# GpSimd's rope order with q first, and a normalise stage written out batch by batch

## The chip, the core and the metric

The kernel runs on one core of one Trainium2 chip. The metric is the device time of one execution in microseconds (us). TensorE does the matmuls (PE in the profile; PEld is its weight load), VectorE (DVE), ScalarE (ACT) and GpSimd (POOL) the elementwise work, and SyncE (SP) issues the DMAs. SBUF is the on-chip memory with 128 partitions, PSUM the eight banks into which TensorE writes.

## The reference

The program is a pre-norm transformer layer on x of shape (8, 512, 512): an attention with 16 heads of 128 and three branches, then an expert layer on the top 128 rows of each batch.

```
x = x + attention(layernorm(x))          # per batch b and head h:
    q, k = rope(z @ Wq), rope(z @ Wk);  v = z @ Wv
    g = sigmoid(z @ Wg)                  # three gates per head and row
    o = g_cmp * o_cmp + g_slc * o_slc + g_swa * o_swa
x = x + experts(layernorm(x))            # not touched by the change
rope(t) = concat(t1*cos - t2*sin, t1*sin + t2*cos)
```

The gate of the compressed branch is masked for the first 64 rows, which have no whole block before them. All eight blocks of 64 rows are selected, so the selected branch is plain causal attention.

## The kernel before

Three stages follow one another, each a block in which every engine has its own instruction list and the engines meet only at semaphores. Each matmul operand is split into a high part in fp32r (written by ScalarE) and the low rest (a subtraction on VectorE or GpSimd), and every product is made of three matmuls: high x high, high x low, low x high.

**normalise** (L141) prepares z = layernorm(x), transposed and split, for all 8 batches, and the gates. Per batch of 4 tiles of 128 rows VectorE takes the statistics (`bn_stats`, `bn_aggr`, ve), ScalarE the square root, VectorE the reciprocal and five small instructions on 128x4 (one Newton step for 1/sqrt and the negative mean times it), ScalarE scales four tiles into z, TensorE transposes them into four PSUM banks, ScalarE copies the banks to xt_hi, VectorE makes xt_lo, and TensorE projects the gates (12 matmuls). ScalarE applies the sigmoid, TensorE turns the result, and VectorE puts it into its place and masks it. The batches run in a software pipeline with a hardware loop over pairs, two input buffers, and z in a buffer of its own.

**attend** (L303) goes through 128 units, one for each head h and batch b, u = 8h + b. Its `steps` give each engine a body for a round: project unit u, score unit u - 1, and finish unit u - 2. For u, TensorE projects q, k and v of one head (L479, 12 matmuls each); ScalarE copies each out of PSUM (L563: s_full for q and k, vt for v). For the rope SP swaps the two halves of s_full over two DMAs into s_swap (L396, L397). GpSimd multiplies by the cosine (`turn_cos`, L440), multiplies the swapped half by the sine (L445) and adds (L448, both in `turn_sin`), and after ScalarE's high split (L574) makes the low one (`low`, L452). ScalarE's order in a round is: copies of q and k, the splits of the transposed probabilities, high split of q, the exponentials of row tiles 3 and 2, high split of k, the exponentials of tiles 1 and 0, copy of v (vt), output copy o_sb, v_hi. TensorE may start the projection of the next unit's k only when vt of the unit before has been copied (`pe.wait_ge(evacuated[2], u)`).

In the last round of a head GpSimd and ScalarE also split the three weight tiles of the next head (`weights.low`, L138). In the round after it SP stores an output and then loads the weights of the head after that:

```
body(first, B - 1, True, True, True)
body(second, 0, True, True, True)      # swaps of unit 8h, then the output store
if not (isinstance(h, int) and h == H - 1):
    weights.load(sp, h + 1)            # three DMAs of 256 KB
with sp.Fori(1, B - 1) as b:           # swaps of unit 8h + 1, ...
```

The third stage (project_and_route, with the experts) is the same in both kernels.

## Time and profile before

| | |
|---|---|
| median of 3 runs | 2588.76 us (2585.17 to 2589.17) |
| the profiled execution's own time | 2585.8 us |
| its span, first to last instruction | 2584.0 us |
| granted TensorE clock, mean | 0.98 |
| TensorE busy | 2453.7 us (95%) |
| VectorE busy | 1843.8 us (71%) |
| GpSimd busy | 1590.1 us (62%) |
| ScalarE busy | 1412.9 us (55%) |

Busy is the time in which an instruction of the engine runs; an engine that is not busy waits for a semaphore. The granted clock is 1.00 at 2.4 GHz and falls towards 0.5 in a stretch in which TensorE ran at 1.2 GHz.

### The profile page before, as it was taken

To read this page: it belongs to the slowest core of one execution; us is meant where nothing else is said; L and a number is where in the kernel's file an instruction comes from. 1 tells how busy PE (TensorE), PEld (TensorE's weight loads), DVE (VectorE), ACT (ScalarE), POOL (GpSimd) and SP (SyncE) were. 2 spreads that over 40 slices of the span, in tenths; PEclk is the share of its full clock that TensorE was granted. 3 is DMA by queue.
4 is the path that set the end of the run, shared out by engine and by line. 5 is a ranking of instruction groups with operands and counts; after the bars stand their busy time and mean duration, and the time that the engine had idled before them with its cause. 6 is when DMAs were issued, how large, how long until landed. Compare 5 with 4: busy or idle time off the path is not lost. (4 is left out here: it accounts for less than half of the span.)

```text
span 2584.0 us, 48592 instructions
## 1 busy us (share of the span) xinstructions
PE 2453.7 (95%) x12944; PEld 2082.9 (81%) x12944; DVE 1843.8 (71%) x5891; ACT 1412.9 (55%) x3810; POOL 1590.1 (62%) x1177
## 2 busy tenths in 40 slices
PE   5799999999999999999999999999996999999998
PEld 4688888888888888888888888888885888887776
DVE  6378888787787888778788878778883566566134
ACT  6466666666665666566666666656663222222442
POOL 0367777777777777677777767777762343343442
PEclk9899999999999999999999999999998999999999
DMA  3222222221212121222222222121215343342366
GB/s 119 65 53 66 61 61 61 61 73 49 71 50 72 50 73 53 69 61 61 61 61 64 57 64 70 50 70 50 61 53 178 118 143 125 119 146 70 103 179 208
DMA packets 145629, 211.74 MB, mean 82 GB/s; under 512 B 14912, under 2 KB 56128, under 8 KB 144576
## 3 DMA queue, kind: packets, MB, share of 16 engines
q1 hardware_dynamic: 145600, 211.37, 27.6%
q8 instruction: 16, 0.26, 0.0%
q14 instruction: 13, 0.11, 0.0%
HBM read 93.87 MB, written 50.33 MB: 56 GB/s over the span
## 5 line engine op out<-in xcount | busy, mean ns | idle before, releaser
L479 PE MATMUL bank<-xt_hi,w_hi 128*128 (+1 forms) x1536 | 630.4, 410 | 43.8 <-ACT vt L563 40.0
L479 PE MATMUL bank<-xt_hi,w_lo 128*128 (+1 forms) x1536 | 607.6, 396 | 0.0
L479 PE MATMUL bank<-xt_lo,w_hi 128*128 (+1 forms) x1536 | 605.3, 394 | 0.0
L440 POOL TENSOR_TENSOR cosed<-s_full,rope 128x512 f32<-128x512 f32 x256 | 329.8, 1291 | 371.1 <-ACT s_full L563 369.5
L479 PEld LDWEIGHTS bank<-xt_hi,w_hi 128*128 128x128 f32 x1536 | 293.1, 191 | 108.9 <-ACT vt L563 46.7
L641 DVE TENSOR_REDUCE shift<-bank 128x1 f32<-128x512 f32 (+3 forms) x512 | 247.9, 484 | 158.7 <-PE bank L508 158.7
L448 POOL TENSOR_TENSOR s_full<-cosed,s_swap 128x512 f32<-128x512 f32 x256 | 331.2, 1294 | 36.7
L445 POOL TENSOR_TENSOR s_swap<-s_swap,rope 128x512 f32<-128x512 f32 x256 | 329.4, 1287 | 39.2 <-DMA s_swap<-s_full 39.2
L479 PEld LDWEIGHTS bank<-xt_hi,w_lo 128*128 128x128 f32 x1536 | 292.4, 190 | 66.6
L479 PEld LDWEIGHTS bank<-xt_lo,w_hi 128*128 128x128 f32 x1536 | 293.9, 191 | 52.7
L452 POOL TENSOR_TENSOR qk_lo<-s_full,qk_hi 128x512 fp32r<-128x512 f32 x256 | 324.8, 1291 | 0.3 <-ACT qk_hi L574 0.3
L579 ACT ACTIVATE pt_hi<-bank 128x384 fp32r<-128x384 f32 (+1 forms) x384 | 174.6, 528 | 250.2 <-PE bank L521 250.2
L791 POOL TENSOR_TENSOR o_lo<-o_raw,o_hi 128x2048 fp32r<-128x2048 f32 x32 | 147.2, 4601 | 254.2 <-ACT o_hi L902 204.5
L563 ACT ACTIVATE s_full<-bank 128x512 f32<-128x512 f32 x256 | 154.5, 603 | 262.0 <-PE bank L479 261.8
L574 ACT ACTIVATE qk_hi<-s_full 128x512 fp32r<-128x512 f32 x256 | 160.4, 626 | 171.9 <-POOL s_full L448 171.9
L645 DVE TENSOR_REDUCE bank<-bank 128x8 f32<-128x512 f32 (+3 forms) x512 | 253.2, 495 | 0.0
L585 ACT ACTIVATE bank<-bank,shift 128x512 f32<-128x512 f32 (+3 forms) x512 | 251.3, 491 | 1.1 <-DVE bank L645 1.0
L591 ACT ACTIVATE win<-win,shift 128x192 f32<-128x192 f32 (+1 forms) x512 | 222.9, 435 | 0.0
L964 PE MATMUL bank<-wo_hi,o_hi 128*128 128x512 f32 x512 | 204.9, 400 | 6.1 <-PEq L390 3.3
L658 DVE SCALAR_TENSOR_TENSOR bank<-bank,coef,cb 128x192 f32<-128x192 f32 (+1 forms) x512 | 206.9, 404 | 0.0
L650 DVE TENSOR_TENSOR pt_lo<-bank,pt_hi 128x384 fp32r<-128x384 f32 (+1 forms) x384 | 206.2, 593 | 0.9 <-ACT pt_hi L579 0.8
L674 DVE SCALAR_TENSOR_TENSOR probs<-win,coef,bank 128x192 f32<-128x192 f32 (+1 forms) x512 | 199.9, 390 | 4.5
(164 smaller groups left out, 5429.2 us busy)
## 6 DMA issues: line engine op xcount, KB each, us to landing
s_swap<-s_full SPq DMA_DIRECT2D x512, 128.0 KB, 2.3
o_scratch<-o_sb SPq DMA_DIRECT2D x128, 256.0 KB, 2.0
o_raw<-o_scratch SPq DMA_DIRECT2D x32, 1024.0 KB, 6.4
xin<-in_L_attn_x SPq DMA_DIRECT2D x16, 1024.0 KB, 5.4
w_raw<-in_L_ffn_W SPq DMA_DIRECT2D x64, 256.0 KB, 3.1
base_scratch<-x SPq DMA_DIRECT2D x8, 1024.0 KB, 4.7
base<-base_scratch SPq DMA_DIRECT2D x32, 256.0 KB, 4.3
out<-base SPq DMA_DIRECT2D x32, 256.0 KB, 2.6
```

The costliest lines, as they stand in the source:

```text
L440: nc.gpsimd.tensor_tensor(cosed[k][:], s_full[k][:], rope[:, 0, :], ALU.mult).then_inc(cos_done[k], 1)
L445: nc.gpsimd.tensor_tensor(s_swap[k][:], s_swap[k][:], rope[:, 1, :], ALU.mult).then_inc(sin_done[k], 1)
L448: nc.gpsimd.tensor_tensor(s_full[k][:], cosed[k][:], s_swap[k][:], ALU.add).then_inc(roped[k], 1)
L452: nc.gpsimd.tensor_tensor(qk_lo[k][:], s_full[k][:], f32(qk_hi[k][:]), ALU.subtract).then_inc(lo_done[k], 1)
L479: last = nc.tensor.matmul(banks[QB[k]][:, :], w[k][:, c, :], v[:, bass.ds(b, 1), c, :], start=(n == 0), stop=(n == 3 * C - 1))
L585: nc.scalar.activation(n, n, ACT.Exp, bias=shift1[:, t:t + 1], scale=-1.0, accum_out=sums[:, 1, t:t + 1]).then_inc(exp_row, 1)
L591: nc.scalar.activation(win[:, t, lo:], win[:, t, lo:], ACT.Exp, bias=shift2[:, t:t + 1], scale=-1.0, accum_out=sums[:, 2, t:t + 1]).then_i ...
L641: nc.vector.tensor_reduce(shift1[:, t:t + 1], n[:, 0:(t + 1) * P], AX.X, ALU.min)
L645: nc.vector.reduce_sum(sc[:, t, 0:nb], n[:, 0:nb * BS].rearrange("p (n s) -> p n s", s=BS), AX.X).then_inc(row_read, 1)
L650: nc.vector.tensor_tensor(pt_lo[:, PTOFF[g]:PTOFF[g] + w], banks[(6, 7, 4)[g]][:, 0:w], f32(pt_hi[:, PTOFF[g]:PTOFF[g] + w]), ALU.subtract ...
L658: return nc.vector.scalar_tensor_tensor(out=to.rearrange("p (n s) -> p n s", s=BS), in0=e, scalar=coef[:, 1, t:t + 1], in1=cb[:, t, b0:b1] ...
L964: last = nc.tensor.matmul(banks[t][:, :], o[k % 2][:, g, t * P:(t + 1) * P], w[:, k * G + g, :], start=(k == 0 and n == 0), stop=(k == K - ...
```

## The change

In attend, GpSimd does q's rope whole (cosine, sine, sum) before it starts k's, and the low split of k's weights moves behind k's sum. The low splits of q and k stay last. The sigmoid over all gates becomes one ScalarE instruction at the start of attend, and the masking one VectorE instruction.

In normalise the loop is gone: every engine has its instructions written out for eight batches, by small functions. x has five input buffers, the first batch is loaded in four parts, scaling writes in place, the transposes use six PSUM banks in turn, and each batch has its own columns for the statistics. The Newton step goes from VectorE to GpSimd (`refine`, six instructions, since GpSimd takes the fused last one as two). ScalarE scales batch i + 1 ahead of the copies of batch i and handles gates last in a round; VectorE only measures, inverts and makes the low parts. Gates are copied without the sigmoid and put into place by ScalarE. The low splits of the first head's weights go from VectorE to GpSimd.

The new text, with the removed lines of normalise left out (they are printed above):

```diff
+    NX, NXB = 5, 6
+    xin = [r(f"xin{s}", [P, T, D]) for s in range(NX)]
...
+    def xbank(i, c):
+        return banks[(i * C + c) % NXB]
     with nc.Block() as block:
         @block.sync
         def _(sp):
+            for t in range(T):
+                sp.dma_start(xin[0][:, t], x[0, t * P:(t + 1) * P, :]).then_inc(first_loaded[t], 16)
+            sp.dma_start(misc[:], misc_d).then_inc(misc_loaded, 16)
+            for b in range(1, B):
+                if b >= NX:
+                    sp.wait_ge(xt_transposed, (b - NX + 1) * C)
+                sp.dma_start(xin[b % NX][:], x[b].rearrange("(t p) d -> p t d", p=P)).then_inc(x_loaded[b % NX], 16)
+                if b == 1:
                     sp.wait_ge(wg_zeroed, 1)
                     sp.dma_start(wg_raw[:, :, 0:3 * H], wg.rearrange("(c p) n -> p c n", p=P)).then_inc(wg_loaded, 16)
             weights.load(sp, 0)
         @block.gpsimd
         def _(pool):
+            g = nc.gpsimd
+            def refine(i):
+                pool.wait_ge(inverted, i + 1)
+                g.tensor_tensor(yy[:, i], y[:, i], y[:, i], ALU.mult).then_inc(newton, 1)
+                pool.wait_ge(newton, i * NN + 1)
+                g.tensor_tensor(yy[:, i], yy[:, i], ve[:, i], ALU.mult).then_inc(newton, 1)
+                pool.wait_ge(newton, i * NN + 2)
+                g.tensor_scalar(yy[:, i], yy[:, i], -0.5, 1.5, ALU.mult, ALU.add).then_inc(newton, 1)
+                pool.wait_ge(newton, i * NN + 3)
+                g.tensor_tensor(y[:, i], yy[:, i], y[:, i], ALU.mult).then_inc(newton, 1)
+                pool.wait_ge(newton, i * NN + 4)
+                g.tensor_scalar(minus[:, i], y[:, i], -1.0, None, ALU.mult).then_inc(newton, 1)
+                pool.wait_ge(newton, i * NN + 5)
+                g.tensor_tensor(minus[:, i], minus[:, i], mv[:, i, :, 0], ALU.mult).then_inc(newton, 1)
+            g.memset(wg_raw[:], 0.0).then_inc(wg_zeroed, 1)
+            refine(0)
+            refine(1)
             pool.wait_ge(wg_split, 1)
+            g.tensor_tensor(wg_lo[:], wg_raw[:], f32(wg_hi[:]), ALU.subtract).then_inc(wg_split, 1)
+            for i in range(2, B):
+                refine(i)
+            for k in range(3):
+                weights.low(pool, g, 0, k)
         @block.vector
         def _(dve):
+            v = nc.vector
+            def measure(i):
+                for t in range(T):
+                    if i == 0:
+                        dve.wait_ge(first_loaded[t], 16)
+                    elif t == 0:
+                        dve.wait_ge(x_loaded[i % NX], 16 * ((i - 1) // NX + 1 if i % NX else i // NX))
+                    v.bn_stats(stats[:, i, t], xin[i % NX][:, t]).then_inc(stats_done, 1)
+                for t in range(T):
+                    dve.wait_ge(stats_done, i * 2 * T + T)
+                    v.bn_aggr(mv[:, i, t], stats[:, i, t]).then_inc(stats_done, 1)
+                dve.wait_ge(stats_done, i * 2 * T + 2 * T)
+                v.tensor_scalar(ve[:, i], mv[:, i, :, 1], EPS, None, ALU.add).then_inc(ve_ready, 1)
+            def invert(i):
+                dve.wait_ge(sd_ready, i + 1)
+                v.reciprocal(y[:, i], sd[:, i]).then_inc(inverted, 1)
+            def low(i):
+                for c in range(C):
+                    dve.wait_ge(xt_hi_ready, i * C + c + 1)
+                    v.tensor_tensor(xt_lo[:, i, c, :], xbank(i, c)[:, :], f32(xt_hi[:, i, c, :]), ALU.subtract).then_inc(xt_lo_ready, 1)
+            measure(0)
+            invert(0)
+            measure(1)
+            measure(2)
+            invert(1)
+            for i in range(B):
+                low(i)
+                if i + 3 < B:
+                    measure(i + 3)
+                if i + 2 < B:
+                    invert(i + 2)
         @block.scalar
         def _(act):
+            def root(i):
+                act.wait_ge(ve_ready, i + 1)
+                nc.scalar.activation(sd[:, i], ve[:, i], ACT.Sqrt).then_inc(sd_ready, 1)
+            def scale(i):
+                act.wait_ge(newton, i * NN + NN)
+                for t in range(T):
+                    nc.scalar.activation(xin[i % NX][:, t], xin[i % NX][:, t], ACT.Identity, bias=minus[:, i, t:t + 1],
+                                         scale=y[:, i, t:t + 1]).then_inc(z_ready, 1)
+            def high(i):
+                for c in range(C):
+                    act.wait_ge(xt_transposed, i * C + c + 1)
+                    nc.scalar.activation(xt_hi[:, i, c, :], xbank(i, c)[:, :], ACT.Copy).then_inc(xt_hi_ready, 1)
+            def copy_gates(i):
+                act.wait_ge(g_projected, i + 1)
+                if i >= 2:
+                    act.wait_ge(g_turned, i - 1)
+                nc.scalar.activation(ge[i % 2][:], banks[6][:, :], ACT.Copy).then_inc(g_copied, 1)
+            def place_gates(i):
+                act.wait_ge(g_turned, i + 1)
+                nc.scalar.activation(gates_v[:, i], banks[7][:, :].rearrange("p (t q) -> p t q", t=T)[:, :, 0:3 * H]
+                                     .rearrange("p t (r h) -> p t r h", r=3), ACT.Copy).then_inc(g_placed, 1)
+            root(0)
+            scale(0)
+            root(1)
+            act.wait_ge(wg_loaded, 16)
+            nc.scalar.activation(wg_hi[:], wg_raw[:], ACT.Copy).then_inc(wg_split, 1)
+            for i in range(B):
+                if i + 1 < B:
+                    scale(i + 1)
+                if i + 2 < B:
+                    root(i + 2)
+                high(i)
+                if i >= 2:
+                    place_gates(i - 2)
+                if i >= 1:
+                    copy_gates(i - 1)
             for k in range(3):
                 weights.high(act, 0, k)
+            place_gates(B - 2)
+            copy_gates(B - 1)
+            place_gates(B - 1)
         @block.tensor
         def _(pe):
+            def turn(i):
+                pe.wait_ge(z_ready, i * T + T)
+                for c in range(C):
+                    if i * C + c >= NXB:
+                        pe.wait_ge(xt_lo_ready, i * C + c - NXB + 1)
                     for t in range(T):
+                        last = nc.tensor.transpose(xbank(i, c)[:, t * P:(t + 1) * P], xin[i % NX][:, t, c * P:(c + 1) * P], m("ident"))
+                    last.then_inc(xt_transposed, 1)
+            def project(i):
+                pe.wait_ge(xt_lo_ready, i * C + C)
+                if i:
+                    pe.wait_ge(g_copied, i)
+                for c in range(C):
+                    for w, v in ((wg_hi, xt_hi), (wg_hi, xt_lo), (wg_lo, xt_hi)):
+                        last = nc.tensor.matmul(banks[6][:, :], w[:, c, :], v[:, i, c, :],
+                                                start=(c == 0 and w is wg_hi and v is xt_hi), stop=(c == C - 1 and w is wg_lo))
+                last.then_inc(g_projected, 1)
+            def turn_gates(i):
+                pe.wait_ge(g_copied, i + 1)
+                if i:
+                    pe.wait_ge(g_placed, i)
+                for t in range(T):
+                    last = nc.tensor.transpose(banks[7][:, t * P:(t + 1) * P], ge[i % 2][:, t * P:(t + 1) * P], m("ident"))
+                last.then_inc(g_turned, 1)
             pe.wait_ge(misc_loaded, 16)
+            turn(0)
+            for i in range(B):
+                if i + 1 < B:
+                    turn(i + 1)
+                if i == 0:
+                    pe.wait_ge(wg_split, 2)
+                if i >= 1:
+                    turn_gates(i - 1)
+                project(i)
+            turn_gates(B - 1)
...
             def body(u, b, project, score, end, split):
                 if project:
-                    for k in range(2):
-                        turn_cos(u, k)
-                        if split is not False:
-                            weights.low(pool, nc.gpsimd, split, k)
-                    for part in (turn_sin, low):
-                        for k in range(2):
-                            part(u, k)
+                    turn_cos(u, 0)
+                    if split is not False:
+                        weights.low(pool, nc.gpsimd, split, 0)
+                    turn_sin(u, 0)
+                    turn_cos(u, 1)
+                    turn_sin(u, 1)
+                    if split is not False:
+                        weights.low(pool, nc.gpsimd, split, 1)
+                    low(u, 0)
+                    low(u, 1)
                     if split is not False:
                         weights.low(pool, nc.gpsimd, split, 2)
...
                 if split is not False:
                     split_weights(split, 2)
+            nc.scalar.activation(gates[:], gates[:], ACT.Sigmoid).then_inc(gates_squashed, 1)
             steps(act, body, spare=lambda: chunks.high_first(act, 0))
         @block.vector
...
             nc.vector.memset(sc, 0.0).then_inc(zeros_set, 1)
             nc.vector.tensor_copy(ident_h[:], m("ident")).then_inc(zeros_set, 1)
             nc.vector.tensor_copy(causal_h[:], m("causal")).then_inc(zeros_set, 1)
-            dve.wait_ge(zeros_set, 3)
+            gc = gates[:, :, 0, :]
+            dve.wait_ge(gates_squashed, 1)
+            nc.vector.tensor_tensor(gc, gc, m("some").rearrange("p (a t) -> p a t", a=1).to_broadcast([P, H * B, T]),
+                                    ALU.mult).then_inc(zeros_set, 1)
+            dve.wait_ge(zeros_set, 4)
             steps(dve, body, spare=lambda: chunks.low_wo(dve, 0))
```

## Rows read from the trace of the kernel before

**Rows 1.** Windows by stage: busy us of each engine, granted clock, DMA share, GB/s.

```profile
0.00:99.30 99.30, 55.84 (x256) 45.89 (x256) 61.55 (x203) 65.33 (x97) 1.99 (x6) 0.90 0.29 96
```

**Rows 2.** Waits from 160 to 1940: total us, times, longest.

```profile
PE bank L479 <- ACT vt L563: 34.5, 29, 2.4
...
POOL s_swap L445 <- DMA s_swap<-s_full: 38.7, 14, 3.1
```

**Rows 3.** Timeline of TensorE: start, us, instruction, idle before and releaser.

```profile
131.46 0.77 PE L479 MATMUL bank<-xt_hi,w_hi 128*128 x1 [3.43 <-ACT vt L563]
...
1017.62 0.50 PE L479 MATMUL bank<-xt_hi,w_hi 128*128 x1 [0.45 <-ACT vt L563]
...
1047.69 0.50 PE L479 MATMUL bank<-xt_hi,w_hi 128*128 x1 [2.08 <-ACT vt L563]
```

**Rows 4.** Windows of two heads, behind the long wait.

```profile
247.60:331.40 83.80, 83.33 (x469) 71.99 (x469) 69.35 (x241) 54.65 (x165) 63.44 (x50) 1.00 0.21 56
...
474.80:560.10 85.30, 84.87 (x468) 73.10 (x468) 69.22 (x241) 54.53 (x165) 63.40 (x50) 0.98 0.21 55
```

**Rows 5.** Timeline of GpSimd in a head's second round.

```profile
1035.22 1.29 POOL L440 TENSOR_TENSOR cosed<-s_full,rope 128x512 f32<-128x512 f32 x1 [1.23 <-ACT s_full L563]
1039.35 1.29 POOL L445 TENSOR_TENSOR s_swap<-s_swap,rope 128x512 f32<-128x512 f32 x1 [2.84 <-DMA s_swap<-s_full]
1040.79 1.29 POOL L448 TENSOR_TENSOR s_full<-cosed,s_swap 128x512 f32<-128x512 f32 x1
1042.04 1.29 POOL L445 TENSOR_TENSOR s_swap<-s_swap,rope 128x512 f32<-128x512 f32 x1
```

**Rows 6.** Timeline of SP's DMA queue in the same round.

```profile
1034.18 0.47 SPq L396 DMA_DIRECT2D s_swap<-s_full  x1
```

**Rows 7.** Line L397, issue to landing: from 1030 to 1040, from 1050 to 1130.

```profile
DMA to landing us min/median/max: 4.1/4.3/4.6
...
DMA to landing us min/median/max: 2.3/2.4/2.4
```

**Rows 8.** Timeline of ScalarE in the same round.

```profile
1044.83 0.62 ACT L574 ACTIVATE qk_hi<-s_full 128x512 fp32r<-128x512 f32 x1
...
1047.04 0.60 ACT L563 ACTIVATE vt<-bank 128x512 f32<-128x512 f32 x1
```

**Rows 9.** Timeline of GpSimd in the round after it, a regular one.

```profile
1053.02 1.29 POOL L440 TENSOR_TENSOR cosed<-s_full,rope 128x512 f32<-128x512 f32 x1 [2.57 <-ACT s_full L563]
```

**Rows 10.** Timeline of one batch of normalise, all engines.

```profile
41.26 2.92 ACT L267 ACTIVATE z<-xin,minus,y 128x512 f32<-128x512 f32 x4
...
43.45 2.47 DVE L202 BATCH_NORM_STATS2 stats<-xin 128x6 f32<-128x512 f32 x4 [0.32 <-issue]
...
46.37 0.17 DVE L208 TENSOR_SCALAR ve<-mv 128x4 f32<-128x4 f32 x1
...
46.76 2.07 ACT L259 ACTIVATE xt_hi<-bank 128x512 f32 x4
...
47.52 2.48 DVE L212 TENSOR_TENSOR xt_lo<-bank,xt_hi 128x512 f32 x4 [0.98 <-ACT xt_hi L259]
```

**Rows 11.** Timeline of ScalarE, four batches later.

```profile
80.36 2.92 ACT L267 ACTIVATE z<-xin,minus,y 128x512 f32<-128x512 f32 x4 [0.39 <-DVE minus L227]
```

**Rows 12.** The page's groups: GpSimd's subtraction of 128x2048, mean ns of one.

```profile
L791 POOL TENSOR_TENSOR o_lo<-o_raw,o_hi 128x2048 fp32r<-128x2048 f32 x32 | 147.2, 4601 | 254.2 <-ACT o_hi L902 204.5
```

**Rows 13.** Timeline of GpSimd, a memset of four columns.

```profile
99.76 0.25 POOL L467 MEMSET shift<- 128x4 f32 x1
```

**Rows 14.** DMA issues at 2.26, x[1]: KB each, us to landing.

```profile
xin<-in_L_attn_x SPq DMA_DIRECT2D x1, 1024.0 KB, 7.4
```

**Rows 15.** Windows of 1 us in the first load; the last column is GB/s.

```profile
4.00:5.00 1.00, 0.00 (x0) 0.00 (x0) 0.00 (x0) 0.00 (x0) 0.00 (x0) 1.00 1.03 385
```

**Rows 16.** ScalarE's groups in normalise: busy us, mean ns, idle before.

```profile
L252 ACT ACT_TABLE_LOAD x7 | 9.0, 1283 | 0.8 <-PEq L1436 0.7
L262 ACT ACT_TABLE_LOAD x6 | 7.7, 1283 | 0.1
```

More of the change, by code:

```diff
@@ L242, in _ @@
-            dve.wait_ge(misc_loaded, 16)
-            steps(dve, body)
-            for k in range(3):
-                weights.low(dve, nc.vector, 0, k)
+            v = nc.vector
[11 more added lines that the diff above has]
+                v.tensor_scalar(ve[:, i], mv[:, i, :, 1], EPS, None, ALU.add).then_inc(ve_ready, 1)
@@ L270, in _ @@
-            steps(act, body)
+            def root(i):
[6 more added lines that the diff above has]
+                                         scale=y[:, i, t:t + 1]).then_inc(z_ready, 1)
```

130 lines of the change are left out of this document (14 added, 116 removed).

## Prediction, made before the change was run

> **What bounds the kernel now.** I read the table by stage first [rows 1]: normalise takes the first 99.3 us of a span of 2584.0, attention the time to about 1965, and the experts, which the change does not touch, the rest. In normalise no engine is busy for more than 66 us of 99.3, so that stage is bound by a loop of waits. In attention TensorE is the bound. The list of waits for the steady part [rows 2] shows how little it idles: 34.5 us in 29 waits, all for ScalarE's copy of v out of PSUM (vt, L563). The timeline of TensorE [rows 3] shows two kinds. In the round where a head ends it idles 0.45 us; there are 15 of these. Two rounds later, in the second round of the next head, it idles about 2 us (2.08 in the row shown); there are 14, and (34.5 - 15 x 0.44) / 14 = 2.0 us. The other six or so rounds of a head show no idle time of TensorE, so nothing that GpSimd gains in them can shorten them.
>
> What causes the long wait is in the next three views. On the DMA queue [rows 6] q's swap is issued at 1034.18, behind three weight loads of 256 KB; it lands late, 4.1 to 4.6 us after issue against 2.3 to 2.4 in the other rounds [rows 7]. GpSimd has both cosine products done at 36.5 and then idles 2.84 us for that DMA [rows 5]; the list has 14 such waits [rows 2]. From 1039.35 on it works without a gap: sine of q, sum of q (1040.79), sine of k (1042.04), sum of k, which ends near 1044.75. ScalarE [rows 8] takes q's split after the sum of q, two rows of exponentials, and k's split at 1044.83, right when the sum of k is there; vt follows at 1047.04, and TensorE resumes at 1047.69 [rows 3]. In this round the time from the landing to TensorE's restart is a chain, and TensorE is at its end.
>
> **The rope order.** GpSimd's body went cos q, cos k, sin q, add q, sin k, add k, low q, low k. Now it is cos q, sin q, add q, cos k, sin k, add k, low q, low k. No instruction is added. DMA issues stay as they are: SP's queue still sends both swaps and the weights in the same order, and what precedes them is ScalarE's.
>
> In the 14 second rounds cos k used to run at 1035.22, inside the time in which GpSimd waits for the DMA anyway [rows 5]. Now it stands behind sin q, and so behind that DMA. GpSimd idles longer before 1039.35 and does cos k after add q: k's sum comes one product later, 1.25 us by the distance from 1040.79 to 1042.04. Queued behind it are ScalarE's k split, the last two rows of exponentials, vt, and TensorE's k projection. ScalarE had no slack there, so all of it is exposed: +1.25 us on a wait of about 2.
>
> The 0.44 us at a head's end will go. There add q comes about 2 us earlier, and ScalarE reaches vt some 0.7 us earlier (k's sum is now ahead of the product w_lo of k, which moves behind it). But TensorE then arrives 0.44 us early at a wait whose end hangs on a DMA, so the 0.44 only lengthens the later wait. Between them lies the first round of the head: w_lo of v, cos q, then sin q at the landing (issue of the second half plus 2.3), then five instructions; I find k's sum 0.1 us later there than now. So I take 1.35 us for each of 14 heads: 18.9 us. Head 15 has no weight load behind it and keeps its 0.44: -0.4. The two rounds before the steady state give -0.3 by the same counting (k later by 0.5 in the first, q's split 2 us earlier in the second).
>
> In regular rounds GpSimd idles 2.57 us after cos q until k has been copied, and does cos k at 1053.02 [rows 9]. Q's swap lands 2.3 to 2.4 us after its issue [rows 7], which falls into that idle time, so sin q can start before and everything ends some tenths earlier. That is worth nothing: TensorE hides it.
>
> **The clock.** After the long wait TensorE sometimes falls from 2.4 to 1.2 GHz. The same 469 matmuls took 83.33 us at a granted clock of 1.00 and 84.87 at 0.98 [rows 4]: 1.5 us. Eight of the 14 heads have the 0.98 of the second row and six the 1.00 of the first. After a wait of 3.43 us the first matmul takes 0.77 us, so it starts slow [rows 3]. The new wait will be 2.0 + 0.44 + 1.35 - 0.1, about 3.6 us, so I let the clock fall in all 14: 6 x 1.5 = +9.0. Bounds 0 and 12 (a fall that lasts longer in some heads).
>
> **Normalise.** Now the loop of a batch takes (80.36 - 41.26) / 4 = 9.8 us [rows 10, 11]. The change takes sigmoid and its table load out of the loop, gates off VectorE, and five of six small instructions (and one more, as the fused one is split) to GpSimd. It loads up to five batches ahead and projects a batch late. What matters is the order that is left. VectorE does low(i), measure(i+3), invert(i+2); ScalarE does scale(i+1), root(i+2), high(i). Scale(i+2) needs invert(i+2), which stands behind measure(i+3), which stands behind low(i), which follows high(i), which stands behind scale(i+1). So each round runs through them one after the other. From the start of a scale, by [rows 10]: four scalings less their overlap 2.8, root 0.2, first high to first low 0.76 (46.76 to 47.52), four lows 2.4, giving 6.16; measure from 43.45 to the end of ve at 46.54, 3.1, gives 9.25; inversion 0.17 gives 9.45. Then GpSimd's six. No instruction of 4 columns with arithmetic is shown there. Between 128x512 (1.29, [rows 5]) and 128x2048 (4.60, [rows 12]) a column costs 2.16 ns, which leaves 0.19 us for a tiny one; a memset of 4 columns took 0.25 [rows 13]; and a dependent one starts 0.15 after its predecessor ends (1039.35 + 1.29 to 1040.79). Six of them: 5 x 0.34 + 0.19 = 1.9 us. Bounds: 1.3 (0.1 each) and 3.0 (0.5 for each step). A round is then 9.45 + 1.9 = 11.4 us, longer than now. Five rounds have a measure in them, the sixth has none (11.4 - 3.1 = 8.3).
>
> GPSIMD Engine Reference of the Trainium skill, section Engine selection, speaks against this move: elementwise work belongs on VectorE, and GpSimd is about twice as slow. The row of 128x2048 at 4601 ns fits its 4497 for that size. By that ratio the six, which with the inversion take about 1.1 us on VectorE (from the last low part, 47.52 + 2.48, to the next scaling, 41.26 + 9.8), would cost 2.5 at most and the total would be 4 us more than mine.
>
> The start: x[1] was issued at 2.26 and landed 7.4 later, at 9.7 [rows 14]; x[2] follows at once now, and 1.05 MB at 385 GB/s [rows 15] is 2.7 us, so it lands at 12.4. Invert(1) is behind measure(2): 12.4 + 3.1 + 0.2, plus 1.9 of GpSimd, gives scale(1) at 17.8. Five rounds of 11.4 lead to scale(6) at 74.8, and 8.3 more to scale(7) at 83.1, against 80.36 now [rows 11]. From there the stage took 18.9 us; now high(6), high(7), two gate projections (12 matmuls each, about 0.23 us apart, twice that at the low clock) with their gate turns follow, by my estimate 15.5 to 20 us, and I take 17.7. Stage end 100.8: +1.5. The bounds of GpSimd's price (7 times -0.6 or +1.1) and of this tail give -5 and +10. The sigmoid over all gates that now opens attention, with its table load, lies in ScalarE's wait for the first projection, and the masking product on VectorE lies before its first scores; without that cover they would cost about 2.8 (a load of 1.28 and 1536 columns) and 0.7. w_lo of the first head on GpSimd lies under the last gates.
>
> **The sum** against the profiled execution's own 2585.8: +1.5 - 0.3 - 0.4 + 18.9 + 9.0 = 2614.5. The median shown, 2588.76, is 3 us above that execution and the lowest run 0.6 below it; I say 2615.
>
> **Rivals.**
> 1. The weights leave earlier. If ScalarE gets ahead by up to 0.7 us in a head's first round, SP's wait for the output copy ends earlier, and the weights and q's swap are issued and land earlier. Then a head costs 0.6 us: 8.4, clock +6, total 2601. For it: the copy does gate SP. Against: k's sum bounds ScalarE in that round. 0.11.
> 2. Normalise gains more than the loop says, as if the table loads set its pace: 12 of 13 go, 12 x 1.28 [rows 16] = 15.4 us, total 2585.8 - 14 + 27 = 2599. Against: the loads stand before instructions that wait for other engines anyway. 0.06. ScalarE: Activation LUTs of the Trainium skill, What ACT_TABLE_LOAD costs, prices a switch at 2.66 us with its drain; by it the gain would be 32 us and the total 2582. The row has 1.28 and no drain beside it.
> 3. The other side: q's swap lands in time. If it landed 3.4 us earlier than at 1039.3, q first would end both kinds of wait: 34.5 us and 8 falls of 1.5, total 2541. It breaks even at a landing 1.35 us earlier. Against it is the fixed order of SP's queue and the 2.84 us that GpSimd waits today. 0.05.
> 4. Both 1 and 2, at about 2587: no difference. 0.04.
> 5. GpSimd's tiny instructions cost 0.6 us a step: six are 3.6, 7 x 1.7 = +12, total 2627. 0.04.
>
> **How the numbers follow.** My forecast has 0.70 and spans 2604 to 2627. The range 2598 to 2627 adds rivals 1 and 2 and leaves out about 0.15. A measurement of this kernel can tell about 0.2%, 5 us. Faster is rival 3, 0.05; the same is rival 4, 0.05 with its surroundings; slower all else, 0.90.
>
> **What would show it.** In the profile after, GpSimd's sin q should wait about 5 us for its DMA in 14 rounds, TensorE should idle 3 to 4 us there and nowhere 0.44, slow matmuls should follow in all heads, and rounds between should still be 13.8 us apart. In normalise scalings should start 11 to 12 us apart, with VectorE's measure between low and invert. Wrong would be: an idle time of TensorE for vt below 40 us in total, or a normalise period under 10 us.

## The result, and the profile after

| | before | after |
|---|---|---|
| median us (lowest to highest), 4 runs each | 2588.44 (2585.17 to 2589.17) | 2621.78 (2618.99 to 2624.49) |
| ratio, 95% interval | | 1.0129 (1.0117 to 1.0141) |
| span of the profiled execution | 2584.0 | 2617.1 |
| normalise, to attention's first matmul | 99.3 | 96.0 |
| attention | 1866.1 | 1902.3 |
| experts | 618.6 | 618.7 |

The changed kernel is slower by 1.3%, 33 us. Normalise, attention and the experts are windows of its profile (span of the stretch, then busy us with instruction counts for TensorE, its weight loads, VectorE, ScalarE and GpSimd, granted clock, DMA share, GB/s):

```profile
0.00:96.00 96.00, 56.22 (x256) 47.01 (x257) 44.58 (x112) 50.38 (x94) 15.41 (x58) 0.86 0.30 100
96.01:1998.29 1902.28, 1820.88 (x9984) 1558.03 (x9985) 1481.06 (x5126) 1186.75 (x3506) 1360.96 (x1076) 0.98 0.22 61
1998.29:2617.00 618.71, 594.16 (x2704) 485.26 (x2704) 302.26 (x563) 177.48 (x209) 227.44 (x96) 0.99 0.42 141
```

Normalise gave 3.3 us [rows 1], attention took 36.2, and the experts are as they were. The same instructions of a stage do not always take the same time: the old normalise took 99.3, 100.2 and 101.1 us in the three kernels shown below that have it, the new one 96.0 to 96.7 in five.

**Attention, the waits.** The list of waits from 160 to 1970 has grown where [rows 2] had 34.5 and 38.7:

```profile
POOL s_swap L487 <- DMA s_swap<-s_full: 227.6, 128, 5.9
...
PEld bank L524 <- ACT vt L608: 74.4, 57, 4.4
PE bank L524 <- ACT vt L608: 54.2, 29, 4.0
```

GpSimd's wait for the swap was there 14 times, 2.8 us each. Now it is there in practically every round, and it is 5.9 us at its longest. TensorE's 54.2 are 14 long waits, one in the second round of each head, of 49.5 us together (27.9 before), and 15 short ones of 4.7 (6.6 before). One of the long ones, in the head of [rows 3, 5, 8], by the timeline of GpSimd, ScalarE and TensorE:

```profile
1052.86 1.29 POOL L487 TENSOR_TENSOR s_swap<-s_swap,rope 128x512 f32<-128x512 f32 x1 [5.85 <-DMA s_swap<-s_full]
...
1055.54 1.30 POOL L482 TENSOR_TENSOR cosed<-s_full,rope 128x512 f32<-128x512 f32 x1
...
1059.52 0.63 ACT L619 ACTIVATE qk_hi<-s_full 128x512 fp32r<-128x512 f32 x1 [1.09 <-POOL s_full L490]
...
1062.39 0.80 PE L524 MATMUL bank<-xt_hi,w_hi 128*128 x1 [4.01 <-ACT vt L608]
```

The product cos k (L482) now stands between sum and sine, behind the late swap; ScalarE waits for k's sum, and TensorE idles 4.01 us where it idled 2.08.

**Attention, the clock.** Windows of 1 us around that wait, the granted clock is the third number from the end:

```profile
1061.00:1062.00 1.00, 0.00 (x0) 0.00 (x0) 0.39 (x2) 1.00 (x7) 0.93 (x1) 0.56 0.00 0
1062.00:1063.00 1.00, 0.61 (x2) 0.52 (x3) 0.82 (x7) 1.00 (x3) 0.00 (x0) 0.50 0.00 0
...
1067.00:1068.00 1.00, 1.00 (x6) 0.81 (x4) 0.00 (x0) 0.09 (x1) 1.00 (x1) 0.53 0.00 0
1068.00:1069.00 1.00, 1.00 (x6) 0.86 (x6) 0.00 (x0) 0.51 (x1) 0.86 (x2) 1.00 0.00 0
```

TensorE idled, the clock went to 0.50 (1.2 GHz) at 1061.1, and it stayed there until 1067.9. I take half of the time that TensorE worked at the low level as what a fall costs: 2.8 us here (5.5 us from 1062.4 to 1067.9). This counts a little too much: in the kernel before, the matmuls of the first projection start 0.43 us apart at the low level and 0.23 at the full one, and the fall of [rows 4] costs 1.7 us by this count where the window is 1.5 longer. Over the heads 2 to 15 I added up windows of half a microsecond behind each long wait, (1 - clock) times TensorE's busy time. Before: 8 falls in 14 heads, 1.7 us each, 13.5 us. After: 14 falls, nine of 1.5 to 1.7 and five of 2.8 to 3.0, 29.4 us.

**Attention, the regular rounds.** Here the timeline of GpSimd and ScalarE shows what was not foreseen. In the middle of a head:

```profile
1121.07 0.62 ACT L608 ACTIVATE s_full<-bank 128x512 f32<-128x512 f32 x1
...
1124.67 1.28 POOL L487 TENSOR_TENSOR s_swap<-s_swap,rope 128x512 f32<-128x512 f32 x1 [1.61 <-DMA s_swap<-s_full]
...
1130.03 1.30 POOL L490 TENSOR_TENSOR s_full<-cosed,s_swap 128x512 f32<-128x512 f32 x1
...
1131.36 0.63 ACT L619 ACTIVATE qk_hi<-s_full 128x512 fp32r<-128x512 f32 x1 [0.47 <-POOL s_full L490]
```

ScalarE copies q (1121.07), SP swaps it, GpSimd waits 1.61 us for the swap and then does sine, sum, cosine, sine, sum without a gap, ScalarE waits for k's sum, splits it, does two rows of exponentials and copies v. The next round's copy of q is behind that copy. This is a loop with no TensorE in it. Its length shows in the distance of the copies of v, from ScalarE's timeline:

```profile
1119.64 0.59 ACT L608 ACTIVATE vt<-bank 128x512 f32<-128x512 f32 x1
...
1133.60 0.59 ACT L608 ACTIVATE vt<-bank 128x512 f32<-128x512 f32 x1
...
1147.68 0.59 ACT L608 ACTIVATE vt<-bank 128x512 f32<-128x512 f32 x1
...
1162.13 0.59 ACT L608 ACTIVATE vt<-bank 128x512 f32<-128x512 f32 x1
```

13.96, 14.08, 14.45 us. Before, the regular rounds were 13.83 apart and these last two of a head 15.05 and 13.59. So the regular rounds are 0.13 to 0.18 us longer each, and the last two together 0.1 shorter. TensorE itself needs 13.83, as the old rounds show, so at first it only loses its lead over ScalarE; towards the end of the head its weight loads wait (57 waits of PEld where there were 29), and the head's end still has a short wait of 0.31.

The same copies of v divide the 36.2 us of attention. "First two" is the stretch from the copy of v of a head's first unit to that of its third, with the late swap, the long wait and its fall of the clock; "other six" goes on to the first unit of the next head. Both are for heads 2 to 15:

| us | before | after | change |
|---|---|---|---|
| start to the end of the first head | 131.3 | 127.3 | -4.0 |
| first two rounds, 14 heads | 14 x 30.65 | 14 x 32.97 | +32.6 |
| other six rounds, 14 heads | 14 x 83.98 | 14 x 84.39 | +5.8 |
| last head | 130.1 | 131.9 | +1.8 |

**Normalise.** ScalarE's scalings start 10.84 us apart, and all wait for GpSimd:

```profile
40.16 2.93 ACT L262 ACTIVATE xin<-xin,minus,y 128x512 f32<-128x512 f32 x4 [5.41 <-POOL minus L202]
...
51.00 2.93 ACT L262 ACTIVATE xin<-xin,minus,y 128x512 f32<-128x512 f32 x4 [5.06 <-POOL minus L202]
```

Between them, VectorE's and GpSimd's part of the round:

```profile
43.70 2.48 DVE L239 TENSOR_TENSOR xt_lo<-bank,xt_hi 128x512 fp32r<-128x512 f32 x4 [5.28 <-ACT xt_hi L268]
46.10 2.46 DVE L225 BATCH_NORM_STATS2 stats<-xin 128x6 f32<-128x512 f32 x4
48.59 0.38 DVE L228 BATCH_NORM_AGGREGATE mv<-stats 128x2 f32<-128x6 f32 x4
...
49.09 0.17 DVE L234 RECIPROCAL y<-sd 128x4 f32<-128x4 f32 x1
```

```profile
49.34 0.20 POOL L192 TENSOR_TENSOR yy<-y 128x4 f32<-128x4 f32 x1 [9.21 <-DVE y L234]
...
50.76 0.20 POOL L202 TENSOR_TENSOR minus<-minus,mv 128x4 f32<-128x4 f32 x1
```

Low parts, measurement, reciprocal, Newton step, next scaling: one after the other, as the prediction's loop has them. The round of [rows 10, 11] was 9.8. The second batch's scaling starts at 18.5 where it started at 21.5 (-3.0), the last one at 80.5 where it started at 80.4, so the six rounds between take back 3.2, and from there to attention it is 15.5 us against 18.9 (-3.4).

### The profile page after: what moved, and what is told of

The parts are those of the page before. It is cut to its first block and busy times, and to the rows that moved or that the text cites. A ratio compares the mean times of both kernels' runs of the same rounds, so it can differ in the third digit from the quotient of the medians.

```text
span 2617.1 us, 48311 instructions
## 1 busy us (share of the span) xinstructions
PE 2471.3 (94%) x12944; PEld 2090.3 (80%) x12944; DVE 1827.9 (70%) x5801; ACT 1414.6 (54%) x3808; POOL 1603.8 (61%) x1228
## 5 line engine op out<-in xcount | busy, mean ns | idle before, releaser
L524 PE MATMUL bank<-xt_hi,w_hi 128*128 (+1 forms) x1536 | 637.6, 415 | 61.1 <-ACT vt L608 59.4
L482 POOL TENSOR_TENSOR cosed<-s_full,rope 128x512 f32<-128x512 f32 x256 | 331.1, 1293 | 220.7 <-ACT s_full L608 217.5
```

Of the source, the lines that this page charges most:

```text
L482: nc.gpsimd.tensor_tensor(cosed[k][:], s_full[k][:], rope[:, 0, :], ALU.mult).then_inc(cos_done[k], 1)
L524: last = nc.tensor.matmul(banks[QB[k]][:, :], w[k][:, c, :], v[:, bass.ds(b, 1), c, :], start=(n == 0), stop=(n == 3 * C - 1))
```

## The experiments

All ratios are to the kernel before, and each median is over 4 to 10 executions. The stages and rounds are those of one profiled execution of each kernel. The last column counts only the falls behind the long waits of heads 2 to 15; every kernel also has falls in the last head and all but newton_dve some in the first.

| kernel | ratio (95%) | median us | attention starts, lasts | first two rounds | other six | falls of the clock, cost |
|---|---|---|---|---|---|---|
| before | | 2588.4 | 99.3, 1866.1 | 30.65 | 83.98 | 8 of 14, 13.5 |
| after | 1.0129 (1.0117 to 1.0141) | 2621.8 | 96.0, 1902.3 | 32.97 | 84.39 | 14, 29.4 |
| norm_only | 0.9969 (0.9955 to 0.9984) | 2579.1 | 96.4, 1866.7 | 30.88 | 83.99 | 9, 15.4 |
| rope_only | 1.0165 (1.0140 to 1.0189) | 2627.6 | 100.2, 1906.7 | 32.59 | 84.96 | 10, 20.3 |
| q_second_only | 1.0083 (1.0061 to 1.0105) | 2607.4 | 96.7, 1894.6 | 32.79 | 83.99 | 14, 27.1 |
| q_but_second | 1.0022 (1.0010 to 1.0034) | 2591.3 | 96.4, 1871.6 | 30.97 | 84.42 | 10, 16.8 |
| before_early_w | 0.9827 (0.9791 to 0.9863) | 2542.6 | 101.1, 1822.0 | 27.46 | 83.96 | none |
| after_early_w | 0.9852 (0.9817 to 0.9886) | 2547.9 | 96.5, 1832.5 | 27.96 | 84.43 | none |
| invert_first | 0.9876 (0.9841 to 0.9911) | 2554.3 | 71.2, 1864.9 | | | 8, 13.7 |
| newton_dve | 1.0116 (1.0080 to 1.0152) | 2614.9 | 92.9, 1900.9 | | | 14, 29.8 |
| best | 0.9708 (0.9693 to 0.9723) | 2510.7 | 71.3, 1819.2 | | | none |
| best_newton | 0.9716 (0.9703 to 0.9729) | 2512.6 | 74.0, 1819.8 | | | none |

**The two halves of the change.** norm_only is the changed kernel with GpSimd's old rope order; rope_only is the kernel before with the new one:

```diff
                 if project:
-                    for k in range(2):
-                        turn_cos(u, k)
-                        if split is not False:
-                            weights.low(pool, nc.gpsimd, split, k)
-                    for part in (turn_sin, low):
-                        for k in range(2):
-                            part(u, k)
+                    turn_cos(u, 0)
+                    if split is not False:
+                        weights.low(pool, nc.gpsimd, split, 0)
+                    turn_sin(u, 0)
+                    turn_cos(u, 1)
+                    turn_sin(u, 1)
...
```

> The normalise stage and the gates of the change, with GpSimd's rope order as before. Theory: all the loss is the rope order's. The stage up to TensorE's first projection of attention is 96.0 us, 3.3 less than before, attention is again 1866 us, the total 2585 us, ratio 0.9987. Rival: the sigmoid, its table load and the new place of the gates cost something in attention; then attention is over 1875 us and the total over 2594.

> The kernel before with nothing but the new rope order on GpSimd. Theory: attention takes 36 us more, 1902, and the total is 2624.5 (ratio 1.014). By the numbers of the prediction alone (28 us) it would be 2616. Rival: the two parts of the change hurt only together, and this one gives under 2600.

norm_only 0.9969, rope_only 1.0165: the loss is the rope order's, and the normalise stage is a small gain. The two deviations add up to 1.0134, and the changed kernel has 1.0129. Attention came out as expected in norm_only (1866.7), though its median, 2579.1, is 6 us under the expected one, and 5 us longer than expected in rope_only (1906.7). In rope_only the regular rounds are slower than in the changed kernel (14.09 us between the copies of v where that has 13.96), with the same instructions in them. The 0.1 us lies at one place: SP issues q's swap 0.77 us after the start of q's copy there and 0.65 after it in the changed kernel, and the rest of the loop is equally long. With the old rope order it is the same (0.75 in before, 0.64 in norm_only); why the new normalise stage, or what comes with it, makes SP earlier is open. rope_only has, for that, fewer falls of the clock.

**Which rounds cost.** Two kernels on top of norm_only, whose GpSimd body takes the new order only in the second round of heads 2 to 16, or in all others (for this the second round stands outside GpSimd's hardware loop):

```diff
+                    other = isinstance(b, int) and b == 1 and not isinstance(u, int)
+                    if other == Q_IN_SECOND:      # True: q_second_only, False: q_but_second
+                        turn_cos(u, 0)
...
+                    else:
...
```

> norm_only, with q first in the 14 or 15 second rounds of a head alone and the old order in all others. The prediction's reason by itself: k's cosine product moves behind the late swap, 1.25 us in each of 14 heads (17.5), and the clock falls in up to 6 more heads (9.0). Theory: 2585 + 26 = 2611, TensorE's long waits 2.0 + 1.25 = 3.3 us each, and the waits of 0.44 stay. Rival: most of the loss comes from the regular rounds; then under 2597.

> norm_only, with q first in all rounds but the second of each head. Theory: in regular rounds q first closes a loop (q's copy on ScalarE, swap, sine, sum, k's rope, k's split, v's copy, next q's copy) of 13.96 us, over TensorE's 13.83; TensorE loses up to 0.7 us a head by it, 10 us in all, and the long wait stays about 2 to 2.4 us: total 2595 to 2600. Rival: the second round is all; then 2585 or, as the waits of 0.44 go, 2580.

Against norm_only the ratio rises by 0.0114 and by 0.0053; together 0.0167, and the changed kernel lies 0.0160 above norm_only. The profiles divide cleanly: with q first in the second round alone, the first two rounds grow by 1.91 us a head and the other six by nothing; with q first everywhere else, the first two grow by 0.09 and the other six by 0.43. By the ratios two thirds of the loss are the late swap and one third the loop; by these rounds it is 26.7 us against 7.3, about four fifths and one fifth. The two readings differ most for q_but_second: its ratio is 0.0053 or 14 us above norm_only's, while its profiled attention is only 4.9 us longer. The executions that were profiled are part of this, 5 us under the median for q_but_second and 3.5 over it for norm_only; the share of the loop is known no better than this. Both medians lie a few us below what was expected, 2607.4 for 2611 and 2591.3 for 2595 to 2600.

**The swap in time.** SP issues the next head's three weight loads right behind the swaps of a head's first round, ahead of the output store for which SP has to wait, instead of behind it:

```diff
             def body(u, b, project, score, end, load=None):
                 if project:
                     swap(u, 0)
                     swap(u, 1)
+                if load is not None:
+                    weights.load(sp, load)
                 if end:
...
-                body(second, 0, True, True, True)
-                if not (isinstance(h, int) and h == H - 1):
-                    weights.load(sp, h + 1)
+                body(second, 0, True, True, True, None if isinstance(h, int) and h == H - 1 else h + 1)
```

> The kernel before, with the three weight loads of the next head issued right behind the swaps of a head's first round, ahead of the wait for the output copy; nothing else moved. Theory: the long wait comes from the weights that stand in front of q's swap; it falls from 2.0 us to under 0.5 in 14 heads, and the 8 falls of the clock go: 2588 - 21 - 12 = 2555. Rival: another instruction ends the wait right behind it; then the wait keeps 1 us or more and the total is over 2570.

> The kernel after, with the weights issued early in the same way. Theory: the cost of the late swap goes (29 us of 42 in attention, and the 28 + 12 us that the old long waits and falls took), and the loop through ScalarE, the swap and GpSimd stays: rounds are 13.9 to 14.0 us apart instead of 13.83, so the total is 10 to 18 us over that of the kernel before with early weights, about 2567. Rival: with the swaps in time q first costs nothing or gains; then it is 2552 or less.

This removes every long wait behind the first head, and every fall of the clock that came with one, in both kernels; the falls in the first and last head stay (12.0 us in before_early_w, 8.0 in after_early_w). SP's queue in before_early_w, where the weights go out a round earlier than the next swap:

```profile
1003.08 0.46 SPq L396 DMA_DIRECT2D s_swap<-s_full  x1
1003.59 0.60 SPq L397 DMA_DIRECT2D s_swap<-s_full  x1
1004.46 0.41 SPq L130 DMA_DIRECT2D w_raw<-in_L_attn_Wq  x1
```

and the issue to landing of line L397 in the second round, where [rows 7] had 4.1 to 4.6:

```profile
DMA to landing us min/median/max: 2.3/2.4/2.4
```

The old order gains 44.1 us of attention by it, from 1866.1 to 1822.0. That is more than its long waits (27.9) and falls (13.5) together, and the median, 2542.6, is 12 us below the expected 2555; where the rest comes from is open. With the swap in time, the new order is still 10.5 us slower in attention than the old one (1832.5 against 1822.0): 6.6 in the other six rounds (14 x 0.47), 7.0 in the first two (14 x 0.50) and 0.8 in the last head, less 4.0 in the opening. So the late swap is not what makes the regular rounds slow. In the medians after_early_w lies only 5.3 us above before_early_w, with intervals that overlap, and not 10 to 18. In the profiled executions the stages around attention take back 9 of its 10.5 us: it starts 4.6 us earlier, and the experts took 617.7 us where they took 622.0. By its number, 2547.9 for "2552 or less", the rival, that q first then costs nothing, came true; but that bound was set for an old order at 2555. Attention, 10.5 us longer, and the rounds in it decide against the rival. The two lists of waits from 180 to 1920, first before_early_w, then after_early_w:

```profile
PEld bank L479 <- ACT vt L563: 12.6, 15, 0.8
```

```profile
POOL s_swap L487 <- DMA s_swap<-s_full: 169.4, 122, 1.7
...
PEld bank L524 <- ACT vt L608: 40.4, 120, 0.9
```

In the old order weight loads wait for v's copy 15 times, once a head. In the new one they do so in nearly every round (120 times), and GpSimd waits for a swap that takes its usual 2.4 us.

**The normalise loop.** In norm_only, VectorE's reciprocal of batch i + 2 is moved ahead of its low parts of batch i, and so are GpSimd's Newton step and ScalarE's scaling that hang on it:

```diff
             for i in range(B):
+                if i + 2 < B:
+                    invert(i + 2)
                 low(i)
                 if i + 3 < B:
                     measure(i + 3)
-                if i + 2 < B:
-                    invert(i + 2)
```

> norm_only, with VectorE's inversion of batch i + 2 ahead of the low parts of batch i and the measuring of batch i + 3. Theory: the 10.84 us of a round of normalise are one loop through scale, high, low, measure, invert and refine; with invert first the loop is cut and the round is what the busiest engine needs, 6.1 to 7.5 us; six rounds gain 20 to 28 us, total 2556. Rival: TensorE at 1.2 GHz, which needs 9.5 us for a batch, sets the round; then the gain is under 9 us.

The stage ends at 71.2 instead of 96.4, 25 us earlier, by a move of one instruction of 0.17 us. The median is 2554.3, as expected (2556). A round is now 6.24 us and nearly all of it is VectorE's own work (low parts 2.49, statistics 2.46, and the small ones; it idles 0.6), and the reciprocal comes long before it is needed:

```profile
34.32 0.18 DVE L234 RECIPROCAL y<-sd 128x4 f32<-128x4 f32 x1 [0.27 <-ACT sd L257]
...
34.81 2.49 DVE L239 TENSOR_TENSOR xt_lo<-bank,xt_hi 128x512 fp32r<-128x512 f32 x4 [0.31 <-ACT xt_hi L268]
...
40.56 0.18 DVE L234 RECIPROCAL y<-sd 128x4 f32<-128x4 f32 x1 [0.27 <-ACT sd L257]
```

**Where the Newton step runs.** In the changed kernel, `refine` moves from GpSimd to VectorE, behind each reciprocal:

```diff
             def invert(i):
                 dve.wait_ge(sd_ready, i + 1)
                 v.reciprocal(y[:, i], sd[:, i]).then_inc(inverted, 1)
+                refine(i)                     # the same six instructions, on VectorE
```

> The kernel after, with the six small instructions of the Newton step on VectorE instead of GpSimd. On GpSimd they took 1.66 us from the inversion's end to the scaling; on VectorE six at a pitch of 0.2 take 1.2 and save a hop. Theory: a round is 10.3 to 10.4 us instead of 10.84, the stage 3 to 4 us shorter, 0.13% of the total. Rival: VectorE is loaded and the round is no shorter.

The stage is 3.1 us shorter (96.0 to 92.9), a round 10.3 instead of 10.8. The whole kernel's 1.0116 (1.0080 to 1.0152) can't be told from the changed one's 1.0129, so only the profile shows it. VectorE's reciprocal and first Newton instruction in newton_dve:

```profile
37.62 0.17 DVE L230 RECIPROCAL y<-sd 128x4 f32<-128x4 f32 x1
37.82 0.16 DVE L216 TENSOR_TENSOR yy<-y 128x4 f32<-128x4 f32 x1
...
38.82 0.16 DVE L226 TENSOR_TENSOR minus<-minus,mv 128x4 f32<-128x4 f32 x1
```

Six take 1.16 us here (37.82 to 38.98) and 1.62 on GpSimd (49.34 to 50.96), 1.4 times as much.

**All that helped, together.** best has the old rope order, the early weights and the reciprocal ahead; best_newton also has the Newton step on VectorE.

> The old rope order, the weights issued right behind the swaps of a head's first round, and the normalise stage written out with VectorE's reciprocal of batch i+2 ahead of its low part of batch i. If the three gains lie in different stretches and simply add: the old order with the early weights was worth 0.0173 of the time (44 to 46 us), the stage 0.0031, the reciprocal ahead a further 0.0093; ratio 0.970, 2510 to 2515 us, the attention stage starting near 72 and lasting about 1822 us. The rival: the early weights of the first head now meet transfers or work of the opening stage that the faster stage has pushed together, or TensorE, which comes to attention sooner, waits there for weights; then the attention stage is longer than 1825 and the ratio stays above 0.975.

> The same with the six small Newton steps of a batch on VectorE, behind its reciprocal, in the place of GpSimd's six. If the loop through GpSimd is what set the stage's length in the changed kernel (3.1 us came of this same move there) and the reciprocal ahead has broken that loop, VectorE is the busiest engine of the stage at 6.24 us a batch, and the six steps now lengthen its batch by 1 to 1.2 us: the stage ends 6 to 8 us later than in the kernel with GpSimd's steps, near 78. The rival: the loop still sets it and the move again gains 3 us, the stage ending near 69. Attention as in the other kernel, 1822 us.

best runs in 2510.7 us, 0.9708 (0.9693 to 0.9723): 3% faster than the kernel before, 4% than the changed one. The gains add, since they lie in different stretches. Its first two stages:

```profile
0.00:71.30 71.30, 47.80 (x256) 38.78 (x257) 45.20 (x112) 50.42 (x94) 15.43 (x58) 1.00 0.40 134
71.32:1890.51 1819.19, 1785.40 (x9984) 1542.50 (x9985) 1480.77 (x5126) 1172.83 (x3506) 1360.63 (x1076) 0.99 0.23 63
```

In best_newton the stage ends 2.7 us later than in best: with the loop cut, VectorE is the bound of the stage, and the move that gained 3.1 us loses. The direction was the expected one, the size not (6 to 8): its rounds are 7.03 us against 6.24, so 0.8 a round rather than 1 to 1.2, and the second batch's scaling comes 1.3 us earlier, at 17.6. The two kernels can't be told apart by their times.

## Why the prediction was right, and where not

The forecast was 2615 and the kernel runs in 2621.8; by profiled executions 2614.5 and 2619.0. That it is so near is in part luck. By parts the forecast missed by +12.0 us in the regular rounds, +2.2 in the last head, -1.4 in the rounds with the late swap, -3.7 in the opening and -4.8 in normalise, and these cancel to +4.3. The direction and the main term rest on the mechanism described; one step of it, that for the regular rounds, was wrong.

**Right: the late swap.** The chain from the landing to TensorE's restart is as described. The long wait was to be 3.6 us and is 3.54 (49.5 / 14). The first two rounds of a head were to grow by 1.25 + 0.1 for cos k, 0.44 for the short wait carried over, and 9.0 / 14 for the clock, 2.43 us together; they grew by 2.33. q_second_only shows that the new order in this one round does it, and before_early_w and after_early_w that a swap in time ends it. That it is the place of cos k is read from the timeline; cos k was not moved by itself.

**Right in mechanism, too small: the clock.** The step "I let the clock fall in all 14: 6 x 1.5 = +9.0" had the right number of falls in the changed kernel, and the wrong price. It rose by 15.9 us (13.5 to 29.4), above the bound of 12: a fall costs 1.7 us, and after some waits of over 3 us 2.8 to 3.0, which no wait of 2 us had shown. The kernel before had one such fall, though, behind the wait of 3.43 us in its first head [rows 3]: TensorE works 5.5 us at the low level there, 2.7 us lost.

```profile
129.00:137.00 8.00, 5.54 (x14) 4.46 (x15) 5.10 (x18) 3.33 (x14) 2.54 (x2) 0.57 0.14 34
```

So the waits of 3.6 us could have been priced by that row too: 14 falls at 1.7 to 2.7 us would have given +10 to +25, and it was 15.9. The increase of the two rounds is yet no larger than foreseen; waits (+1.54) and clock (+1.14) add up to 2.68, and about 0.35 of it is not seen in the rounds' length. That part of the slow work lies in time that the loop of the regular rounds takes anyway is likely, but was not tested. That falls come in all 14 heads is a matter of these executions: in rope_only the waits are as long, and after one of 3.51 us there was none. TensorE's timeline there, and the window behind it (clock 1.00):

```profile
484.09 0.50 PE L482 MATMUL bank<-xt_hi,w_hi 128*128 x1 [3.51 <-ACT vt L566]
```

```profile
484.10:567.90 83.80, 83.80 (x466) 71.24 (x467) 68.64 (x237) 54.73 (x162) 61.72 (x49) 1.00 0.21 56
```

**Wrong: the regular rounds.** The step that failed is "so sin q can start before and everything ends some tenths earlier. That is worth nothing: TensorE hides it", and with it the 0.44 us at a head's end that "will go". In both orders k's sum is the last of five products in a row. In the old order they start with cos k, when k has been copied; in the new one with sin q, when q's swap has landed. A regular round of the kernel before shows which comes first:

```profile
1104.98 0.60 ACT L563 ACTIVATE s_full<-bank 128x512 f32<-128x512 f32 x1
...
1106.25 0.59 SPq L397 DMA_DIRECT2D s_swap<-s_full  x1
...
1107.70 0.60 ACT L563 ACTIVATE s_full<-bank 128x512 f32<-128x512 f32 x1 [2.12 <-PE bank L479]
...
1108.37 1.29 POOL L440 TENSOR_TENSOR cosed<-s_full,rope 128x512 f32<-128x512 f32 x1 [1.43 <-ACT s_full L563]
```

The swap of q is issued at 1106.25 and lands 2.3 to 2.4 us later, near 1108.6; cos k starts at 1108.37, 3.39 us after the start of q's copy. So sin q could only start later. In the changed kernel it starts 3.60 us after q's copy (1124.67 against 1121.07), and k's sum, k's split and the copy of v come about 0.2 us later than they did. In the old order GpSimd waits for k's copy out of PSUM, which TensorE times; every round is tied anew to TensorE's pace. In the new order GpSimd waits for q's swap, which hangs on ScalarE's copy of q, which stands behind its copy of v, which stands behind k's split: the loop closes without TensorE. Its parts are 3.61 us from q's copy to sin q, 5.36 to the start of k's sum, 1.33 to k's split, 2.23 to v's copy and 1.43 to the next copy of q, 13.96 in all (means of 33 regular rounds), and that is longer than TensorE's 13.83. The other six rounds were to become 0.44 us shorter and became 0.41 longer: 14 x 0.85 = 12 us of the miss. The short wait did not go; of 6.6 us 4.7 are left. q_but_second and after_early_w show the loop by itself, with +0.43 and +0.47 in these rounds. That "rounds between should still be 13.8 us apart", in the prediction's last paragraph, is what the profile refutes.

**The opening and the last head.** The opening was to give 0.3 and gave 4.0. The clock accounts for about that much: before, three stretches at the low level cost 6.1 us between attention's start and 138, and now one costs 1.7 (attention's first matmul takes 0.47 us where it took 0.71). The last head was to give 0.4 and cost 1.8: half of it up to the last copy of v, by the same loop, and half behind it, where falls of the clock cost 6.4 us and not 5.2.

**Normalise: the loop right, its size too large.** The order of the loop is the foreseen one, and invert_first shows that it was what set the stage. But a round is 10.84 and not 11.4: from a scaling to the reciprocal's end it takes 9.10 where the sum had 9.45, and the six instructions with their handover 1.74 where it had 1.9 (0.285 from one to the next, not 0.34). The loop begins at 18.5, not 17.8, but the last scaling is at 80.5, not 83.1, and the tail 15.5, not 17.7, the lower end of its own estimate. So the stage is 3.3 us shorter instead of 1.5 longer. The sign was wrong, within the bounds given. The section Engine selection of GPSIMD Engine Reference in the Trainium skill has GpSimd at about twice VectorE's time for operations with two inputs, as four of the six are; for these small instructions the runs show 1.4 times, and that the move costs 3.1 us in this loop and gains 2.7 in the one of best.

**The rivals.** The weights did not leave earlier by themselves: their first load is issued 1.87 us after a head's first copy of v in both kernels, and sin q of the second round starts 8.7 us after it before and 8.8 now. The table loads did not set the old stage's pace. 12 of 13 are gone from the stage, and it gains 3.3 us; and in the old stage ScalarE still idles behind each load, for ve and for the gates' projection:

```profile
46.57 0.20 ACT L252 ACTIVATE sd<-ve 128x4 f32<-128x4 f32 x1 [1.10 <-DVE ve L208]
...
50.67 0.60 ACT L262 ACTIVATE ge<-bank 128x512 f32<-128x512 f32 x1 [0.54 <-PE bank L294]
```

The one for the sigmoid, now at the start of attention, lies in ScalarE's wait for the first projection, as the timeline shows with the sigmoid and the copy of q behind it:

```profile
95.97 1.28 ACT L677 ACT_TABLE_LOAD   x1 [0.26 <-PEq L170]
97.27 1.49 ACT L677 ACTIVATE gates<-gates 128x1536 f32<-128x1536 f32 x1
99.02 0.60 ACT L608 ACTIVATE s_full<-bank 128x512 f32<-128x512 f32 x1 [0.27 <-PE bank L524]
```

By the price of 2.66 us a switch in What ACT_TABLE_LOAD costs (ScalarE: Activation LUTs of the Trainium skill) the stage would by my estimate have gained 32; it did not, since those loads were hidden behind ScalarE's waits. The small instructions cost 0.285 us a step and not 0.6. And the rival on the other side, the swap in time, had nearly the right price for a false premise: it would have ended the long waits, as after_early_w shows, but with q first it would have been 2548 and not 2541.

## What to carry to other kernels

When an engine's instructions are put into another order, write down for each of its waits what times the thing waited for. A wait for the bound engine's result ties the round to that engine; a wait for something that hangs on the engine's own last round, or on a neighbour's, closes a loop, and then the loop's length has to be compared with the bound engine's round, even by a tenth of a microsecond. Both waits stand in the trace of before: here the swap landed 0.2 us behind the copy that it was to replace as the gate. Where a short transfer gates a chain, look first at what stands ahead of it in its queue: here three weight loads issued one round earlier were worth more (44 us) than the order of the work behind them (36 to 41 us). And in a pipeline written out by hand, an instruction of 0.2 us that stands behind 5 us of other work on its engine can set the whole round.

## What the runs showed of the hardware

- After idle times of TensorE of 1.3 to 2.6 us the clock fell in 8 to 10 of 14 heads (before, norm_only, q_but_second, invert_first), and after those of 2.6 to 4.1 us in all 14 of three kernels, but in only 10 of 14 of rope_only. The length of the wait alone does not decide it: there is a fall after 1.80 us in invert_first, and none after 2.44 in q_but_second and after 3.72 in rope_only. A fall cost, by half of the slow work, 1.4 to 1.7 us, or, after waits of 3.3 us and more, in some heads 2.6 to 3.1.
- Without the long waits of heads 2 to 15 and their falls attention became 44.1 us shorter, where the two had been counted at 41.4.
- Dependent instructions of 128x4 on GpSimd run 0.19 to 0.22 us each and start 0.285 apart; on VectorE 0.16 to 0.17 and 0.20 apart.
- A swap issued behind three loads of 256 KB landed 3.8 to 4.9 us after its issue in the kernel before, and 2.3 to 2.4 with nothing in front.
